# A two-layer graph network on one core: x loaded and measured in three parts, and the second pass's node blocks computed from degree totals

**Profiler page.** The page is one execution under the profiler, slowest core; times in us unless marked ns, Lnnn a source line. Parts: engine busy times, 40 slices in busy tenths (PEclk is TensorE's granted clock), DMA queues, the critical chain, the costliest instruction groups (busy, mean ns, idle before and its releaser), DMA issues. The chain is left out here.

```text
span 3885.9 us, 77527 instructions
## 1 busy us (share of the span) xinstructions
PE 3291.4 (85%) x18554; PEld 2791.8 (72%) x18554; DVE 2506.2 (64%) x6608; ACT 1569.3 (40%) x3665; POOL 2400.8 (62%) x2437
## 2 busy tenths in 40 slices
PE   2599999999999999986699982777777777748997
PEld 1399999999999999974588861555555555527886
DVE  7789988888888777777422241566666666662345
ACT  2566666666666666645588841000000000012332
POOL 1055567777777777667777776777777777750000
PEclk9899999999999999996799986999999999978999
DMA  4133333333333333301000011333333333300000
GB/s 121 54 87 84 83 85 83 85 82 86 85 84 85 87 84 84 86 23 27 2 1 1 1 45 28 103 105 104 105 105 105 104 105 105 104 24 25 19 19 28
DMA packets 329243, 265.47 MB, mean 68 GB/s; under 512 B 247988, under 2 KB 277745, under 8 KB 329061
## 3 DMA queue, kind: packets, MB, share of 16 engines
q0 software_dynamic: 100816, 207.58, 19.0%
q1 hardware_dynamic: 222974, 52.96, 6.8%
q10 hardware_dynamic: 5396, 4.32, 0.4%
HBM read 242.08 MB, written 21.99 MB: 68 GB/s over the span
## 5 line engine op out<-in xcount | busy, mean ns | idle before, releaser
L572 POOL DMA_INDIRECT W<-h,erec x1564 | 1521.8, 973 | 772.1 <-issue 374.6
L1044 PE MATMUL bank<-W 128*128 128x256 f32 x3128 | 780.5, 393 | 219.6 <-DMA W<-h,erec 215.9
L1044 PEld LDWEIGHTS bank<-W 128*128 128x128 f32 x3128 | 565.1, 190 | 435.9 <-issue 353.1
L918 PE MATMUL bank<-m_sb,W 128*128 128x256 f32 x3128 | 739.0, 379 | 0.0
L577 POOL DMA_INDIRECT rec_s<-R x541 | 555.8, 1027 | 164.9 <-issue 164.9
L918 PEld LDWEIGHTS bank<-m_sb,W 128*128 128x128 f32 x3128 | 594.3, 190 | 77.3
L1561 DVE SCALAR_TENSOR_TENSOR X<-bank,rs,X 128x256 f32 x782 | 342.3, 479 | 364.9 <-PE bank L1044 364.0
L661 ACT ACTIVATE st<-st (+3 forms) x11 | 2.4, 222 | 1120.6 <-DVEq L1177 1120.5
L705 ACT ACTIVATE W<-bank 128x512 f32<-128x512 f32 x391 | 233.5, 597 | 526.4 <-PE bank L918 514.3
L929 PEld LDWEIGHTS bank<-W 128*128 128x128 f32 x3128 | 410.5, 191 | 21.6 <-DVE W L1330 1.5
L1302 DVE SCALAR_TENSOR_TENSOR W<-W,bank 128x512 f32<-128x512 f32 x391 | 266.6, 682 | 237.6 <-ACT W L708 231.9
(11 more groups left out here) (282 smaller groups left out, 3957.2 us busy)
## 6 DMA issues: line engine op xcount, KB each, us to landing
W<-h,erec POOLq DMA_INDIRECT x1564
attr<-in_edge_attr SPq DMA_DIRECT2D x390, 50.0 KB, 1.8
h<-W SPq DMA_DIRECT2D x100, 128.0 KB, 1.7
rec_s<-R POOLq DMA_INDIRECT x541
erec<-rec_d SPq DMA_DIRECT2D x391, 3.0 KB
erec<-rec_s SPq DMA_DIRECT2D x391, 3.0 KB, 1.7
X<-in_x SPq DMA_DIRECT2D x1, 6144.0 KB
out_x<-W SPq DMA_DIRECT2D x24, 256.0 KB, 2.1
```

The lines of the kernel that those rows point to most:

```text
L572: eng.indirect_dma_start(out=Gt[:, a % GSET, g, :], out_offset=None, in_=table[:, :], in_offset=where).then_inc(s_out[a % GSET], 16)
L918: ins = eng.matmul(bank[4 + b][:, g * H:(g + 1) * H], S1[:, b, k, g * P:(g + 1) * P], m2_sb[:, k, :], start=False, stop=(k == 1 and g == G ...
L1044: ins = eng.matmul(bank[b][:, j * H:(j + 1) * H], hot, Gt[:, a % GSET, g, :], start=(g == 0), stop=(g == GRP - 1))
```

**Timings so far.**

| what | value |
|---|---|
| median of 3 runs (lowest, highest) | 3884.19 us (3882.82, 3885.22) |
| profiled execution: time, span | 3887.96 us, 3885.9 us |
| mean granted TensorE clock | 0.954 of full speed |
| PE, DVE, ACT, POOL busy | 3291.4, 2506.2, 1569.3, 2400.8 us |
| chain that ended last | PE 18%, DMA 13%, issue 3%, POOL 2%, DVE 1% |
| PE busy, 71.4 to 168.2 us | 71.76 us, at a granted clock of 0.93 |
| PE busy, 200 to 300 us | 100.00 us, at a granted clock of 0.98 |
| start of phase 2's weight loads | 1683.7 us |

**Task.**

```python
h1  = layernorm(x) @ aw_W + aw_b
Wf  = ssp(ssp(edge_attr @ m1_W + m1_b) @ m2_W + m2_b) * C(edge_weight)[:, None]
agg = segment_sum(h1[src] * Wf, dst)            # first pass over the edges
x   = x + (ssp(agg @ o1_W + o1_b) @ o2_W + o2_b)
x   = x + ffn_of_the_top_half(layernorm(x))
h2  = layernorm(x) @ W.T
x   = x + segment_sum(vals[:, None] * h2[dst], src)   # second pass, by src
x   = x + mixture_of_experts(layernorm(x))
```

**Modification.** x comes in three parts (tiles 0 to 14, 15 to 34, 35 to 49), each with a semaphore of its own; a part is measured and its statistics are combined just before its tiles, the second and third inside the tile loop. The edge arrays are loaded in rows 0 to 111 and 112 to 124; the neighbour array is cut to one column. The ends of the first pass's supertiles come from `dst` itself, early, and its windows are worked out before the tiles. Counting by dst, its schedule and the reordering of edges move into the dense branch of phase 1. Counting by src stays on ScalarE: 10 blocks before the first tile, then one a tile. The clearing of XT moves from GpSimd to ScalarE, the copies of src and dst into the records from VectorE to GpSimd. SyncE no longer waits at the barrier of phase 0 before the first loads of phase 1. The node blocks of the second pass come from the running sum of the src totals, before h2, and the load of ends from `rec_s` is gone.

```diff
+CHUNKS = ((0, 15), (15, 35), (35, 50))
+SPLIT = 112
+EARLY_COUNTS = 10
...
-                eng.wait_ge(s_phase, 5 * n)
+                if stay:
+                    eng.wait_ge(s_phase, 5 * n)
...
 # sync
-            eng.dma_start(dst_i, two(dst)).then_inc(s_edges, 16)
-            eng.dma_start(src_i, two(src)).then_inc(s_edges, 16)
-            eng.dma_start(nxt_i[0:ROWS - 1, :], two(dst[1:1 + (ROWS - 1) * COLS])).then_inc(s_edges, 16)
...
-            eng.dma_start(X[:, 0:FULL, :], x[0:FULL * P, :].rearrange("(t p) f -> p t f", p=P)).then_inc(s_x, 16)
+            for v, a in ((dst_i, dst), (src_i, src), (ew, edge_weight)):
+                for part in (slice(0, SPLIT), slice(SPLIT, ROWS)):
+                    eng.dma_start(v[part, :], two(a)[part, :]).then_inc(s_edges, 16)
...
+            load_x(0)
...
+            eng.dma_start(ends[:, 0, 0:NT - 1], whole[:, :, 0]).then_inc(s_win, 16)
+            eng.dma_start(ends[:, 1, 0:NT - 1], whole[:, :, SUP - 1]).then_inc(s_win, 16)
...
+            for k in range(1, len(CHUNKS)):
+                load_x(k)
...
-            load_ends(rec_d, 1)
-            phase_end(eng, 0)
+            eng.wait_ge(s_wfirst, 1)
+            phase_end(eng, 0, stay=False)
...
             store_h(h2, p2["out"], s_h[1])
-            eng.wait_ge(s_order, 2)
-            load_ends(rec_s, 0)
+            eng.wait_ge(s_order, 3)
             phase_end(eng, 5)
 # gpsimd
-            eng.memset(XT[:, :, :], 0.0).then_inc(s_zero, 1)
+            eng.memset(R[96:P, 8192:8192 + 3 * COLS], 0.0).then_inc(s_gl, 1)
...
+            eng.memset(rankc, 0.0).then_inc(s_gl, 1)
...
+            eng.tensor_copy(rec[:, :, 0], src_i).then_inc(s_gl, 1)
+            eng.tensor_copy(rec[:, :, 1], dst_i).then_inc(s_gl, 1)
...
 # scalar
+            for k in range(2):
+                eng.activation(XT[:, k, :].rearrange("p (a n) -> p a n", n=TILES),
+                               zero50[:, :].unsqueeze(1).to_broadcast([P, P, TILES]), ACT.Copy)
...
-            root(1)
-            transposed(p1, lambda t, a: xT[:, a, :, :], "mm", fills=((0, TILES // 5, count_src, None),))
+            for b in range(EARLY_COUNTS):
...
+                count_one(b, (scanc, maskc)[b % 2])
+            root(1, slice(*CHUNKS[0]))
+            transposed(p1, lambda t, a: xT[:, a, :, :], "mm",
+                       fills=((0, 2, count_src, lambda: root(2, slice(*CHUNKS[1]))),
+                              (2, 7, count_src, lambda: root(3, slice(*CHUNKS[2]))),
+                              (7, (TILES - EARLY_COUNTS) // NSET, count_src, None)))
...
 # tensor
             node_products(p1)
-            count_edges()
-            schedule(1)
...
-            cast_first(0)
+            count_edges(1)
             phase_end(eng, 0)
...
             schedule(2)
+            eng.wait_ge(s_mq, 3)
+            eng.matmul(bank[6][:, 0:NT], vcast[:, :], from_q, start=True, stop=True)
+            eng.matmul(bank[7][:, 0:NT], vcast[:, :], to_q, start=True, stop=True).then_inc(s_sched, 1)
             node_products(p2)
-            cast_first(1)
...
 # vector
-            eng.wait_ge(s_x, 32)
-            measure_all()
-            statistics(1)
+            def statistics_of(k):
+                lo, hi = CHUNKS[k]
+                eng.wait_ge(s_x[k], 16 if k < len(CHUNKS) - 1 else 32)
+                for t in range(lo, hi):
+                    measure(t, tile_of_x(t), s_stat)
+                statistics(1, slice(lo, hi), k)
...
-            node_tiles(p1, s_h[0], finish1, fills=((0, TILES // 5, count_dst, None),))
-            eng.wait_ge(s_cnts, TILES + 1)
+            statistics_of(0)
+            node_tiles(p1, s_h[0], finish1, fills=((0, 2, None, lambda: statistics_of(1)),
+                                                   (2, 7, None, lambda: statistics_of(2))))
...
-            schedule(0, 1)
...
             places_begin(chain, 1, 256)
...
-            windows(0)
             phase_end(eng, 0)
...
-            schedule(1, 2)
+            schedule(chain, 1, 2)
+
+            def blocks_of_supertiles():
+
+                chain(eng.tensor_tensor_scan(s50[:, 6, :], tot[:, 1, :], zero50[:, :], 0.0, ALU.add, ALU.add))
+                chain(eng.tensor_tensor(s50[:, 5, :], s50[:, 6, :], ident[:, 0:TILES], ALU.mult))
+                chain(eng.tensor_reduce(c1[:, 2:3], s50[:, 5, :], AX.X, ALU.add))
+                chain(eng.tensor_scalar(to_q, iota_f[:, 0:NT], float(SUP), float(SUP - 1), ALU.mult, ALU.add))
+                chain(eng.tensor_scalar(to_q, to_q, float(E - 1), None, ALU.min))
+                chain(eng.tensor_scalar(to_q, to_q, c1[:, 2:3], None, ALU.is_ge))
...
+                    link(eng.tensor_scalar(nbase[:, 0:NT], from_q, float(-P), None, ALU.mult))
+                    link(eng.tensor_copy(blk_i[0:1, 0:NT], from_q[0:1, :]))
...
+            blocks_of_supertiles()
...
             node_tiles(p2, None, finish2)
-            windows(1)
             phase_end(eng, 5)
```

More of the change, by code:

```diff
@@ L189, in gnn_ffn_kernel @@
         ends = W[0:1, 4096:4096 + 2 * NT].bitcast(I32).rearrange("p (k t) -> p k t", k=2)
+        from_q, to_q = W[:, 3584:3584 + NT], W[:, 4096:4096 + NT]
         spread, first_f = W[0:1, 3072:3072 + NT], W[0:1, 3584:3584 + NT]
@@ L257, in gnn_ffn_kernel @@
         s_edges = sem("s_edges")
-        s_big = sem("s_big")
-        s_x = sem("s_x")
+        s_x = [sem(f"s_part{k}") for k in range(len(CHUNKS))]
         s_w = sem("s_w")
@@ L279, in gnn_ffn_kernel @@
         s_win, s_wfirst, s_wcast = (sem("s_" + n) for n in ("win", "wfirst", "wcast"))
-        s_narrow = [sem(f"s_narrow{k}") for k in range(2)]
+        s_narrow = sem("s_narrow")
         s_rec2 = [sem(f"s_rec2{k}") for k in range(LSET)]
@@ L307, in gnn_ffn_kernel, with phase_end @@
         s_stage, s_att, s_perm, s_fin = (sem("s_" + n) for n in ("stage", "att", "perm", "fin"))
-        def phase_end(eng, k):
+        def phase_end(eng, k, stay=True):
             if k in (2, 3, 4):
@@ L382, in _, with load_x @@
         def _(eng):
-            eng.wait_ge(s_big, 1)
             two = lambda a: a.rearrange("(p c) -> p c", c=COLS)
-            eng.dma_start(dst_i, two(dst)).then_inc(s_edges, 16)
-            eng.dma_start(src_i, two(src)).then_inc(s_edges, 16)
-            eng.dma_start(nxt_i[0:ROWS - 1, :], two(dst[1:1 + (ROWS - 1) * COLS])).then_inc(s_edges, 16)
-            eng.dma_start(nxt_i[ROWS - 1:ROWS, 0:COLS - 1],
-                          dst[1 + (ROWS - 1) * COLS:E].rearrange("(p c) -> p c", p=1)).then_inc(s_edges, 16)
-            eng.dma_start(ew, two(edge_weight)).then_inc(s_edges, 16)
-            eng.dma_start(X[:, 0:FULL, :], x[0:FULL * P, :].rearrange("(t p) f -> p t f", p=P)).then_inc(s_x, 16)
-            eng.wait_ge(s_zero, 2)
-            eng.dma_start(X[0:TAIL, FULL, :], x[FULL * P:N, :]).then_inc(s_x, 16)
-            eng.wait_ge(s_zero, 5)
+            for v, a in ((dst_i, dst), (src_i, src), (ew, edge_weight)):
+                for part in (slice(0, SPLIT), slice(SPLIT, ROWS)):
+                    eng.dma_start(v[part, :], two(a)[part, :]).then_inc(s_edges, 16)
+            eng.wait_ge(s_zero, 1)
+            eng.dma_start(nxt_i[0:ROWS - 1, 0:1], two(dst)[1:ROWS, 0:1]).then_inc(s_edges, 16)
+            def load_x(k):
+                lo, hi = CHUNKS[k][0], min(CHUNKS[k][1], FULL)
+                eng.dma_start(X[:, lo:hi, :], x[lo * P:hi * P, :].rearrange("(t p) f -> p t f", p=P)).then_inc(s_x[k], 16)
+            load_x(0)
+            whole = dst[0:(NT - 1) * SUP].rearrange("(e t s) -> e t s", e=1, s=SUP)
+            point = lambda a: a.rearrange("(e n) -> e n", e=1)
+            eng.dma_start(ends[:, 0, 0:NT - 1], whole[:, :, 0]).then_inc(s_win, 16)
+            eng.dma_start(ends[:, 1, 0:NT - 1], whole[:, :, SUP - 1]).then_inc(s_win, 16)
+            eng.dma_start(ends[:, 0, NT - 1:NT], point(dst[(NT - 1) * SUP:(NT - 1) * SUP + 1])).then_inc(s_win, 16)
+            eng.dma_start(ends[:, 1, NT - 1:NT], point(dst[E - 1:E])).then_inc(s_win, 16)
+            for k in range(1, len(CHUNKS)):
+                load_x(k)
+            eng.wait_ge(s_zero, 3)
+            eng.dma_start(X[0:TAIL, FULL, :], x[FULL * P:N, :]).then_inc(s_x[-1], 16)
+            eng.wait_ge(s_zero, 6)
             eng.dma_start(attr_s[E:E + SUP, :].rearrange("(p g) f -> p (g f)", g=GRP), attr[:, 0, :]).then_inc(s_sent, 16)
@@ L442, in loads1 @@
             def loads1(count, narrow):
+                if not narrow:
+                    eng.wait_ge(s_order, 2)
                 def load1(k, u, do):
@@ L507, in _ @@
         def _(eng):
-            eng.memset(nxt_i, FAR).then_inc(s_big, 1)
+            eng.memset(nxt_i[:, 0:1], FAR).then_inc(s_zero, 1)
             eng.memset(m1e[:, :, :], 0.0).then_inc(s_zero, 1)
@@ L524, in _, with rearrange_edges, scatter_dst @@
             eng.iota(pos_all, [[1, COLS]], base=SUP, channel_multiplier=COLS).then_inc(s_const, 1)
-            eng.memset(XT[:, :, :], 0.0).then_inc(s_zero, 1)
```

(212 more changed lines are left out.)

22 lines of the change are left out of this document (6 added, 16 removed).

**Predicted.** The prediction took VectorE to set the first stage's order, with everything between that stage and the second hand-over shifting rigidly. Its terms, 23 + 3 + 21 + 12 = 59 us, gave 3825 us, range 3808 to 3848.

**Effect.** The kernel now needs 1.8% less time.

The changed kernel takes 3812.98 us (median of 4 runs, 3811.84 to 3815.11) beside 3883.53 us of the kernel before on the same chip: a ratio of 0.9818, 95% interval 0.9801 to 0.9835. That is 70.6 us less, within 64 and 77 us by the interval. The profiled execution took 3815.11 us, with a span of 3813.0 us and a mean granted clock of 0.958 (before 0.954).

What follows compares the result with a forecast made beforehand.

Steps and rivals of the forecast that it cites:

- 16 us of stall inside the loop: First stage's tile loop: measuring the two later parts of x inside it was to stall it some 16 us.
- The start of the tiles, forecast 23 us earlier: First stage: first tile normalised 23 us earlier than 71.45 us, since only the first 15 tiles are measured ahead.
- a start near 48 us: First stage: estimated time of the first normalised tile, with edge preparation and bias split still ahead of it.
- The loop, forecast 3 us shorter: First stage's tile loop: 96.8 us was to become about 93, from ScalarE's pace plus the stall for measuring.
- 78 us of ScalarE's pace: Tile loop: ScalarE's copies, counts and read-outs were to take about 1.6 us a tile, 78 us in all.
- Behind the loop, forecast 21 us: End of first stage: schedule, memsets and windows shrink from 22.6 to about 4 us; earlier edge records give 3 more.
- earlier first edge records: End of first stage: the first edge records can already be there when the tail ends, a further 3 us gained.
- The second hand-over, forecast 12 us: Before the second pass: new block arithmetic hidden; 14.3 us of loading and casting the list's ends shrink to about 2.
- the remainder of about 2 us: Second hand-over: what was to be left behind the last scatter of the 14.3 us there before.
- The way to the other side: Edge work, 1,490 us: granted clock five per cent lower costs 75 us, ending at about 3900 us; slower overall given 0.02.

**Why the prediction was right, and where its terms were off.**

The prediction was 59 us faster, 3825 us, in a range of 3808 to 3848; measured were 70.6 us and 3812.98 us. Direction and structure were right; two terms of the sum were too small and one too large.

**The main cause.** The first stage gave 65.0 of the 72.9 us between the two profiled spans, above all because VectorE, which set its pace, lost work. With its 50 counts of edges by dst put back into the loop, and little else (two casts ahead of it, a clear of 0.7 us behind it), the kernel took 3852.6 us and lost 36.8 us of the gain; the loop grew by 36.4 us. Behind the loop 22.6 us of schedule, clears and windows shrank to 2.4 us; that term is read from the rows and was not undone by itself. The split of the edge arrays into 112 and 13 rows brought 6.8 us, the second hand-over 9.0 us; each was undone alone and came back as 6.8 and 8.9 us in the trace.

The part that gives the change its name, measuring x in three parts, brought nothing: with all 50 tiles measured before the first, the kernel took 3812.2 us, at 0.981 of the kernel before, beside 0.982 with the parts. The first tile then starts at 57.5 instead of 40.4 us, but the loop takes 61.9 instead of 83.8 us. Read that way, without the parts, the first stage's gain is plain: the tiles start 14.0 us earlier than before the change, the loop is 34.9 us shorter, and VectorE's tail behind it 20.2 us shorter. The forecast's own terms had the parts at a loss too: some 11 us less of measuring ahead of the first tile, against 16 us of stall inside the loop.

**The start of the tiles, forecast 23 us earlier, measured 31.1.** The step that failed was the estimate of a start near 48 us, in two ways that worked against each other. It gave no price to the earlier landing of the edge arrays: VectorE's first comparison started at 11.6 instead of 26.3 us, 14.8 us earlier. And it took too little for what follows: from that comparison to the first tile 28.8 us passed (45.1 before). Counted from 26.3 us that gives a start near 55 us, an estimate from these two rows. With each array in one transfer of 125 rows the comparison started at 18.4 and the first tile at 46.3 us; that this is close to the forecast is luck, since 8 us of the earlier landing are still in it.

**The loop, forecast 3 us shorter, measured 13.0.** The forecast added 78 us of ScalarE's pace, 1.6 us a tile, and 16 us of stall for the two measurements inside the loop. The step that failed was the first term: without the measurements inside, the loop took 61.9 us. The forecast charged a count to all 50 tiles, though 40 have one in the loop. And it added copy, count and read-out, but in the timeline copies beside counts follow each other every 1.21 us (74.82, 76.03, 77.24 us): each of the three starts before the one ahead of it has ended, the read-out at 75.94 us while the count runs to 76.04. The stall of 16 us was too small: the measurements cost 22.0 us, 17.4 of them as TensorE standing still and 4.6 as longer busy time at a granted clock of 0.88 instead of 1.00.

**Behind the loop, forecast 21 us, measured 21.0.** That the total hit is luck, by an exchange: 20.2 instead of 18.6 us came from VectorE, and 0.8 instead of 3 from earlier first edge records. The step that failed was that these records could already be there once SyncE no longer waits at the barrier. It issued its first load only at 127.08 us, behind VectorE's last instruction at 126.61. The traces show it held by the stores of h1 and not by VectorE: in those of the changed kernel and all its edits that load comes 2.4 us behind the last store, for whose landing SyncE waits, and with the counts put back it went out 0.5 us before VectorE was done.

**The second hand-over, forecast 12 us, measured 9.0.** That the new block arithmetic hides behind the scatters was right: VectorE waits 56.9 us for the first record. The step that failed was the remainder of about 2 us. Behind the last scatter 5.4 us pass, of which 3.3 are GpSimd's drain, an instruction that each engine issues before it counts the barrier up: with that drain alone left out, 2.1 us passed. Before the change the 14.3 us of loading and casting the ends stood there, longer than the drain, so it did not show.

**The way to the other side** that the forecast named, a granted clock five per cent lower in the edge pass, did not come: from the first gather to the next phase's weight loads it was 1488.7 us before (195.00 to 1683.7) and 1487.0 us after (130.04 to 1617.0), at a granted clock of 1.00 in both.

**What to carry to other kernels.**

Before splitting a load so that work can start early, see who sets the pace behind it: here measuring in parts moved the start by 17 us and gave it all back as pauses and a lower clock, while work taken off the pacing engine paid for 37 us. Price an engine's pace in a loop by the distance of its instructions in a timeline rather than by the sum of their durations. When a wait is removed, look for what it covered, such as a drain on the engine that ended last.

**What the hardware showed that was not expected.**

- The 128x128 identity matrix took 10.75 us on VectorE before the change, beside GpSimd's clear of the buffer XT of 10.84 us that had begun 0.16 us earlier; with that clear on ScalarE it took 0.29 us. The instruction behind it, of the same shape, then took 2.12 us beside a clear of 2.09 us on GpSimd. The Trainium skill, "SBUF — State Buffer", section "SBUF: two separate sides", states that VectorE, in a mode that uses two ports, and GpSimd share a pair of ports as an exclusive lock, which the one that starts first holds for its whole instruction; these two traces agree, though no row shows the mode. It cost nothing on this path before, since VectorE still waited 6.4 us for the edge arrays. Before the change:

```profile
5.37 10.84 POOL L525 MEMSET XT<- 128x12800 f32 x1
5.53 10.75 DVE L1070 TENSOR_SCALAR ident<-iota_f,pidx 128x128 f32<-128x128 f32 x1
```

- The granted clock of the tile loop went with TensorE's pauses: 1.00 (2.4 GHz throughout) without any, 0.88 with the two measurements inside, 0.83 (both between 1.2 and 2.4 GHz in the mean) with the counts as well; the 128x256 matmul took 394, 419 and 454 ns in the mean.
- GpSimd's drain behind indirect scatters whose landing had already been waited for took 3.3 us: 5.4 us from the last scatter to the next phase's first load with it, 2.1 without.
